# Attention's first step loaded inside the inputs stage, last parts stored during attention, one buffer for padded values

### What does this kernel compute?

```python
x = x + 0.5 * moe_ffn(_layernorm(x))
x = x + _L0_attn_ref(_layernorm(x), Wq, Wk, Wv, Wo)      # the stage of the change
x = x + 0.5 * moe_ffn(_layernorm(x))
...

def _L0_attn_ref(x, Wq, Wk, Wv, Wo):
    ...
    q = (x @ Wq).reshape(B, T, H, Dh)
    k = (x @ Wk).reshape(B, T, H, Dh)
    v = (x @ Wv).reshape(B, T, H, Dh)
    scores = jnp.einsum('bthd,bshd->bhts', q, k)
    mask = jnp.tril(jnp.ones((T, T), dtype=scores.dtype))
    scores = scores * mask
    attn = jax.nn.softmax(scores / T ** 0.5, axis=-1)
    out = jnp.einsum('bhts,bshd->bthd', attn, v).reshape(B, T, H * Dh)
    return out @ Wo
```

### What does the change do?

Parts of the odd batches, padded v, and the stacks and v of attention's even steps become buffers that outlive the first block. Padded v has one buffer instead of two, and keeping the v of chunk c waits for the store of chunk c-1. Step 0 is loaded in the first block, ahead of chunk 3's stores and once the stores of batch 0 and of the v of chunks 0 to 2 have landed. The first block ends without waiting for the last batch's parts and v to land; `attention` waits for that on the queue before it loads step 1. Stacks of the odd steps, their v, `inv_wide` and `out_n` lie in the room of parts and padded v, and the three weights lie in it at the start.

```diff
--- before.py
+++ after.py
@@ -1152,7 +1152,17 @@
             chunk(CHUNKS - 1, 1, last=True)
 
 
-def attention_inputs(nc, tag, x, w, const, qk_parts, v_rows):
+def load_half(sp, qk_parts, stacks, b, g, half, here):
+
+    cols = slice(half * 512, (half + 1) * 512)
+    for which, stack in enumerate(stacks):
+        rows = qk_parts[which, b, g * GH:(g + 1) * GH, :, cols]
+        for row, part, n in RUNS[which]:
+            sp.dma_start(stack[row * DH:(row + n) * DH, :, cols],
+                         rows[:, part * DH:(part + n) * DH, :].rearrange("h r t -> r h t")).then_inc(here, 16)
+
+
+def attention_inputs(nc, tag, x, w, const, qk_parts, v_rows, kept):
 
     with ExitStack() as ctx:
         ctx.enter_context(nc.cleanup_on_exit())
@@ -1167,7 +1177,8 @@
             return nc.alloc_semaphore(f"{tag}_{name}")
 
         TQ = 4
-        weight = {n: sb(n, list(w[n].shape)) for n in w}
+        room = kept["parts"][:, :, :, :].rearrange("p m r t -> p (m r t)")
+        weight = {n: room[:, 2 * KD * D * k:2 * KD * D * (k + 1)].bitcast(F32).rearrange("p (k d) -> p k d", k=KD) for k, n in enumerate(w)}
         xn = sb("xn", [P, CT, D])
         weight_hi = {n: sb(n + "_hi", list(w[n].shape), R32) for n in w}
         weight_lo = {n: sb(n + "_lo", list(w[n].shape), R32) for n in w}
@@ -1177,8 +1188,8 @@
         mean_var = sb("mean_var", [P, CT, 2])
         var_eps = sb("var_eps", [P, CT])
         rstd = sb("rstd", [P, CT])
-        parts = sb("parts", [P, 2, TQ, 3, 2 * CH], BF16)
-        v_pad = sb("v_pad", [P, 2, CT, HEADS, 2 * DH])
+        parts = [sb("parts", [P, TQ, 3, 2 * CH], BF16), kept["parts"]]
+        v_pad = kept["v_pad"]
 
         half = psum("half", [P, 2, CH])
         qk = psum("qk", [P, 4, CH])
@@ -1204,12 +1215,12 @@
         s_parts = sem("parts_ready")
         s_pad = sem("v_kept")
         s_pads = sem("v_pad_set")
-        s_st = [[sem(f"parts_stored_{m}_{par}") for m in range(TQ)] for par in ("even", "odd")]
-        s_vst = [sem("v_stored_even"), sem("v_stored_odd")]
+        s_st = [[sem(f"parts_stored_{m}_even") for m in range(TQ)], kept["parts_stored"]]
+        s_vst = kept["v_stored"]
 
         def part_of(c, m, r):
 
-            return parts[:, c // 2 % 2, m, r, c % 2 * CH:(c % 2 + 1) * CH]
+            return parts[c // 2 % 2][:, m, r, c % 2 * CH:(c % 2 + 1) * CH]
 
         def tiles(c, t, n=1):
             return slice(c * CT + t, c * CT + t + n) if isinstance(c, int) else bass.ds(c * CT + t, n)
@@ -1288,7 +1299,7 @@
                 pool.tensor_tensor(xn[:, :, :], xn[:, :, :], wide(rstd[:, :]), ALU.mult).then_inc(s_xn, 1)
 
             inverse(0)
-            pool.memset(v_pad[:, :, :, :, :], 1.0).then_inc(s_pads, 1)
+            pool.memset(v_pad[:, :, :, :], 1.0).then_inc(s_pads, 1)
             for n, name in enumerate(("wq", "wk", "wv")):
                 if name == "wv":
                     norm_apply(1)
@@ -1317,9 +1328,9 @@
 
             def keep_v(c, par, r):
                 act.wait_ge(s_v, 2 * c + r + 1)
-                if not (isinstance(c, int) and c <= 1):
-                    act.wait_ge(s_vst[par], 16 * (c // 2))
-                act.activation(v_pad[:, par, 2 * r:2 * r + 2, :, 0:DH],
+                if c:
+                    act.wait_ge(s_vst, 16 * c)
+                act.activation(v_pad[:, 2 * r:2 * r + 2, :, 0:DH],
                                v_ps[:, r, :, :].rearrange("p a (h d) -> p a h d", d=DH), ACT.Copy).then_inc(s_pad, 1)
 
             def chunk(c, par, first=False, last=False):
@@ -1411,20 +1422,29 @@
                     sp.wait_ge(s_parts, c * TQ + m + 1)
                     for r in range(PARTS):
                         here = qk_parts[m // 2, c // 2, (m % 2) * P // DH:(m % 2 + 1) * P // DH, r * DH:(r + 1) * DH, :]
-                        sp.dma_start(here, parts[:, c // 2 % 2, m, r, :]).then_inc(s_st[c // 2 % 2][m], 16)
+                        sp.dma_start(here, parts[c // 2 % 2][:, m, r, :]).then_inc(s_st[c // 2 % 2][m], 16)
                 sp.wait_ge(s_pad, 2 * c + 2)
                 sp.dma_start(rows[:, tiles(c, 0, CT), :],
-                             v_pad[:, par, :, :, :].rearrange("p t h d -> p t (h d)")).then_inc(s_vst[par], 16)
+                             v_pad[:, :, :, :].rearrange("p t h d -> p t (h d)")).then_inc(s_vst, 16)
+
+            def load_first_step():
+                for m in range(TQ):
+                    sp.wait_ge(s_st[0][m], 16 * PARTS)
+                sp.wait_ge(s_vst, 16 * 3)
+                for half in range(2):
+                    load_half(sp, qk_parts, kept["stacks"], 0, 0, half, kept["loaded"])
+                sp.dma_start(kept["v_group"][:, :, :], rows[:, 0:BT, 0:P]).then_inc(kept["loaded"], 16)
 
             for c in range(CHUNKS):
+                if c == 3:
+                    load_first_step()
                 chunk(c, c % 2)
-            for par in range(2):
-                for m in range(TQ):
-                    sp.wait_ge(s_st[par][m], 16 * PARTS * CHUNKS // 4)
-                sp.wait_ge(s_vst[par], 16 * CHUNKS // 2)
-
-
-def attention(nc, tag, x, w, const, qk_parts, v_rows, den_rows):
+            for m in range(TQ):
+                sp.wait_ge(s_st[0][m], 16 * PARTS * CHUNKS // 4)
+            sp.wait_ge(kept["loaded"], 16 * (2 * sum(map(len, RUNS)) + 1))
+
+
+def attention(nc, tag, x, w, const, qk_parts, v_rows, den_rows, kept):
 
 
 
@@ -1448,9 +1468,10 @@
 
         STEPS = B * HG
         HALF = 512
-        qs = [sb(f"q_stack{i}", [QK_ROWS + M_ROWS, GH, T], BF16) for i in range(2)]
-        ks = [sb(f"k_stack{i}", [QK_ROWS + M_ROWS, GH, T], BF16) for i in range(2)]
-        vg = [sb(f"v_group{i}", [P, BT, P]) for i in range(2)]
+        room = kept["parts"][:, :, :, :].rearrange("p m r t -> p (m r t)")
+        qs, ks = ([kept["stacks"][which], room[0:QK_ROWS + M_ROWS, which * GH * T:(which + 1) * GH * T].rearrange("p (h t) -> p h t", h=GH)]
+                  for which in range(2))
+        vg = [kept["v_group"], kept["v_pad"][:, 0:CT // 2, :, :].rearrange("p a h d -> p (a h d)").rearrange("p (n f) -> p n f", n=BT)]
         probs = sb("probs", [P, 2, GH, T])
         max_of = sb("max_of", [P, 2, GH, BT])
         max_half = sb("max_half", [P, GH * BT])
@@ -1465,8 +1486,7 @@
         out_raw = sb("out_raw", [P, T])
         den = sb("den", [P, GH * BT])
         inv = sb("inv", [P, GH * BT])
-        inv_wide = sb("inv_wide", [P, T])
-        out_n = sb("out_n", [P, T])
+        inv_wide, out_n = (room[:, (2 * GH + 2 * n) * T:(2 * GH + 2 * n + 2) * T].bitcast(F32) for n in range(2))
 
         a_ps = psum("a", [P, 2, HALF])
         b_ps = psum("b", [P, 3, HALF])
@@ -1497,6 +1517,7 @@
 
         s_ld = [sem(f"half{half}_loaded_{par}") for par in ("even", "odd") for half in range(2)]
         s_ldv = [sem("v_loaded_even"), sem("v_loaded_odd")]
+        s_room = sem("parts_of_inputs_stored")
         s_vm = sem("v_masked_tile_ready")
         s_ones = sem("constants_set")
         s_floor = sem("maxima_floor_set")
@@ -1561,12 +1582,7 @@
 
             def load(it, par, half):
 
-                b, g = it // HG, it % HG
-                for which, stack in ((0, qs), (1, ks)):
-                    here = qk_parts[which, b, g * GH:(g + 1) * GH, :, half * HALF:(half + 1) * HALF]
-                    for row, part, n in RUNS[which]:
-                        sp.dma_start(stack[par][row * DH:(row + n) * DH, :, half * HALF:(half + 1) * HALF],
-                                     here[:, part * DH:(part + n) * DH, :].rearrange("h r t -> r h t")).then_inc(s_ld[2 * par + half], 16)
+                load_half(sp, qk_parts, (qs[par], ks[par]), it // HG, it % HG, half, s_ld[2 * par + half])
 
             def load_v(it, par):
                 b, g = it // HG, it % HG
@@ -1607,10 +1623,16 @@
                     load(it + 2, par, 1)
                     load_v(it + 2, par)
 
-            for it in range(2):
-                for half in range(2):
-                    load(it, it, half)
-                load_v(it, it)
+            for half in range(2):
+                sp.sem_inc(s_ld[half], 16 * sum(map(len, RUNS)))
+            sp.sem_inc(s_ldv[0], 16)
+            for s_stored in kept["parts_stored"]:
+                sp.wait_ge(s_stored, 16 * PARTS * CHUNKS // 4)
+            sp.wait_ge(kept["v_stored"], 16 * CHUNKS)
+            sp.sem_inc(s_room, 1)
+            for half in range(2):
+                load(1, 1, half)
+            load_v(1, 1)
             max_rows(0, 0)
             for it in range(STEPS):
                 step(it, it % 2)
@@ -1659,6 +1681,8 @@
             pool.memset(masked_out[:, T - 1:T], 0.0).then_inc(s_ones, 1)
             for i in range(2):
                 pool.wait_ge(s_ones, 1 + i)
+                if i == 1:
+                    pool.wait_ge(s_room, 1)
                 pool.memset(ks[i][QK_ROWS:QK_ROWS + M_ROWS, :, :], -1.0).then_inc(s_ones, 1)
             pool.wait_ge(s_ones, 3)
             step(0, first=True)
@@ -2583,8 +2607,18 @@
```

(14 more changed lines are left out.)

### Where does the old version spend its time?

How to read it: one execution, slowest core, us unless ns; L and a number is a source line. 1 busy time by engine, 2 the same in 40 slices (tenths; PEclk the granted TensorE clock), 3 DMA queues, 4 the chain that set the end, 5 groups by cost and what they waited for, 6 DMA issues and landing times. The chain is left out here.

```text
span 2803.3 us, 42644 instructions
## 1 busy us (share of the span) xinstructions
PE 2530.5 (90%) x12828; PEld 1644.3 (59%) x12828; DVE 1996.6 (71%) x3959; ACT 1420.1 (51%) x2662; POOL 875.4 (31%) x813
## 2 busy tenths in 40 slices
PE   6999988599999999699999799997888888789999
PEld 5888867244444444378888677774333333267776
DVE  5666657477777777156665587784999999868776
ACT  3232325166666666323232476664555555357665
POOL 1010114123323333201010121211999989721120
PEclk9999989599999999799999799997989989889999
DMA  5212116523232222031212110111323222111121
GB/s 165 66 48 69 45 49 232 129 51 79 66 77 70 76 66 58 17 122 47 71 43 75 32 61 31 61 61 45 88 89 86 88 86 88 43 61 61 53 76 53
DMA packets 145157, 202.08 MB, mean 72 GB/s; under 512 B 22977, under 2 KB 73089, under 8 KB 144769
## 3 DMA queue, kind: packets, MB, share of 16 engines
q1 hardware_dynamic: 145024, 200.51, 23.9%
HBM read 173.28 MB, written 26.77 MB: 71 GB/s over the span
## 5 line engine op out<-in xcount | busy, mean ns | idle before, releaser
L1754 DVE TENSOR_REDUCE a_max_of<-a_a 128x1 f32<-128x512 f32 (+3 forms) x608 | 382.9, 660 | 139.3 <-PE a_a L1833 83.5
L1682 ACT ACTIVATE a_probs<-a_b 128x512 f32<-128x512 f32 (+3 forms) x768 | 334.8, 498 | 145.0 <-PE a_b L1845 113.0
L2413 PE MATMUL a_y<-a_hc,w_ident 128*128 128x512 f32 x512 | 305.5, 697 | 33.2 <-POOL a_hc L2238 31.4
L2238 POOL TENSOR_TENSOR a_hc<-a_h,a_c_ring 128x512 f32<-128x512 f32 x256 | 324.3, 1276 | 24.2 <-DVE a_h L2152 14.0
L773 DVE SCALAR_TENSOR_TENSOR a_hid<-a_u,a_gelu_b,a_gate_bc 128x512 f32<-128x512 f32 x320 | 237.0, 744 | 125.4 <-ACT a_u L969 94.5
L376 ACT ACTIVATE a_silu<-a_x 128x512 f32<-128x512 f32 x160 | 95.5, 598 | 455.3 <-PE a_x L466 455.3
L233 DVE TENSOR_TENSOR a_prod<-a_silu,a_x 128x512 f32<-128x512 f32 x160 | 110.0, 688 | 233.0 <-PE a_x L472 226.7
L969 ACT ACTIVATE a_u<-a_u,w_f_b 128x512 f32<-128x512 f32 x336 | 219.9, 656 | 103.6 <-PE a_u L1074 102.2
L1829 PE MATMUL a_a<-a_k_stack,a_q_stack 96*128 96x512 bf16 (+3 forms) x768 | 236.2, 346 | 39.7 <-DMA a_k_stack<-qk_parts 24.9
L1633 POOL TENSOR_SCALAR_AFFINE_SELECT a_probs<-a_probs 128x512 f32<-128x512 f32 x128 | 81.6, 638 | 410.4 <-ACT a_probs L1682 410.4
L1845 PE MATMUL a_b<-a_q_stack,a_k_stack 99*128 99x512 bf16 (+3 forms) x768 | 198.7, 333 | 11.2 <-ACT a_probs L1682 7.3
(11 more groups left out here) (276 smaller groups left out, 6176.1 us busy)
## 6 DMA issues: line engine op xcount, KB each, us to landing
a_gate_bc<-gate_rows SPq DMA_DIRECT2D x288, 256.0 KB, 3.7
a_c_ring<-c_rows SPq DMA_DIRECT2D x128, 256.0 KB, 3.2
qk_parts<-a1i_parts SPq DMA_DIRECT2D x48, 256.0 KB
v_rows<-a1i_v_pad SPq DMA_DIRECT2D x8, 1024.0 KB, 8.1
a_v_group<-v_rows SPq DMA_DIRECT2D x16, 512.0 KB, 4.3
a_inv_wide<-den_rows SPq DMA_DIRECT2D x64, 128.0 KB
a_b_ring<-c_rows SPq DMA_DIRECT2D x32, 256.0 KB, 4.0
a_q_stack<-qk_parts SPq DMA_DIRECT2D x32, 192.0 KB, 2.9
```

What stands on the lines that cost most here:

```text
L1682: act.activation(probs[:, j % 2, h, lo:hi], b_ps[:, n % 3, lo % HALF:(hi - 1) % HALF + 1], ACT.Exp, scale=float(T) ** -0.5).then_inc(s_exp, 1)
L1754: dve.tensor_reduce(max_of[:, lo // HALF, heads[0]:heads[-1] + 1, i], a_ps[:, n % 2, 0:len(heads) * (hi - lo)].rearrange("p (h k) -> p h k ...
L2238: pool.tensor_tensor(hc[:, s % 4, :], h[:, s % 4, :], c_ring[:, i % RING, :], ALU.mult).then_inc(s_hc, 1)
L2413: pe.matmul(y_ps[:, m, :], const["ident"][:, :], hc[:, s % 4, :], start=False, stop=(s >= SLOTS - 2)).then_inc(s_y, 1)
```

### What were the times without the change?

| | us |
|---|---|
| median of 3 runs | 2806.24 |
| lowest and highest | 2800.28, 2806.78 |
| the profiled execution, its own time | 2805.03 |
| span of the profile | 2803.3 |
| busy in the span: TensorE (PE) | 2530.5 (90%) |
| busy: VectorE (DVE) | 1996.6 (71%) |
| busy: ScalarE (ACT) | 1420.1 (51%) |
| busy: GpSimd (POOL) | 875.4 (31%) |
| mean granted TensorE clock | 0.941 of full speed |

### What was expected?

The prediction took the SyncE queue to set the end of the inputs stage. Stops of 25.6 us less 12 us gained before the first score made 14 us slower: 2820 us likeliest, range 2803 to 2833 us.

### Faster or slower?

The kernel needs nearly the same time, 0.3% more.

| | before | after |
|---|---|---|
| median, us | 2806.24 (11 runs, 2800.28 to 2815.85) | 2815.01 (11 runs, 2811.80 to 2818.96) |
| span of the profile, us | 2803.3 | 2815.1 |
| mean granted TensorE clock | 0.941 | 0.939 |
| first score of attention, us | 519.84 | 527.68 |
| first row maxima ready on ScalarE, us | 550.23 | 558.04 |

The changed kernel is slower: ratio 1.003, 95% interval 1.002 to 1.004, or 8.8 us between the medians. The inputs stage begins at the same time in both traces (its first layer norm statistics at 396.19 us before, 396.33 after).

What follows compares the result with a forecast made beforehand.

Steps and rivals of the forecast that it cites:

- the joint: Passage from the inputs stage's last v store to attention's first score; removing the landing wait and loads there gains 12 us.
- Stops of ScalarE: Keeping v of chunks 2, 4 and 6 waits for the previous v store: 4, 16 and some 5 us, about 25 together.
- The 8.1 us from issue to landing: Inputs stage: chunk 1's v store, issued at 439.62 us, lands 8.1 us later, at 447.7, after chunk 2 wants the buffer.
- the 464 of the forecast: SyncE queue: chunk 3's stores run from 464 to 478 us, after chunk 2's v lands and 7 us of early loads.
- Stops pass through to the last stores: End of the inputs stage: chunk 7's stores begin at 517 us instead of 491.38 and are issued by 532.
- the way in which the forecast said it could come out faster: ScalarE and TensorE catch up through pipeline slack, only the 12 us gain remains, giving 2794 us; chance of faster 0.12.
- 507.5, the time of the forecast if nothing else moved: Attention's first score follows the issue of the last v store at about 507.5 us instead of 519.84: 12 us gained.
- The sum, +14 us: Whole change: 25.6 us of delay less 12 us gained makes 14 us slower, first score near 534 us.

### Why was the prediction right: the stops of the single v buffer outweighed the joint?

The main cause is the single buffer for padded v. In the kernel before with that edit alone the time went from 2805.8 to 2815.4 us (ratio 1.0034, 1.0022 to 1.0047), as much as the whole change (8.8 us, 1.003). With two buffers and the last stores still landing during attention, but no early load, it was 2806.4 us against 2805.0 (1.0006, 0.9993 to 1.0018).

The single buffer is enough for the loss, but two buffers are not enough to take it away from the changed kernel. With two buffers and the early load kept, the kernel took 2813.6 and 2811.5 us in two runs, against 2805.8 and 2805.0 beside them. The two costs don't add up: with one buffer the time is the same with the early load (2815.0 us) and without it (2814.9).

Point by point:

- **Stops of ScalarE, forecast about 25 us from 4, 16 and 5.** The forecast took the store of an odd chunk's v to stand behind twelve stores of parts, and ScalarE to stop in its list until it had landed. The trace after shows it before the v of chunks 2, 4 and 6: 4.17, 13.43 and 3.27 us, together 20.9. Mechanism and places were right; the term was 4.7 us too large. The 8.1 us from issue to landing held for the stores behind twelve of parts, which landed after 8.0, 8.4 and 7.4 us. It did not hold for the store of an even chunk's v, which is issued alone: chunk 2's landed after 4.3 us. So chunk 3's stores began at 459.3 us instead of the 464 of the forecast, and the second stop was 13.4 us instead of 16.
- **Stops pass through to the last stores, forecast to begin at 517 us.** They began at 510.95 instead of 491.38: 19.6 us of shift for 20.9 us of stops. No slack in the pipeline took them up, so the way in which the forecast said it could come out faster did not happen. The 6 us of error are the 4.7 above and some 1.5 us by which ScalarE's first keeping of v came earlier (420.42 against 421.98). That is a gain of the single buffer which the forecast left out: GpSimd fills it with ones ahead of the split of the weights, and half the buffer took it 1.80 us instead of 3.51.
- **12 us gained at the joint.** From the issue of the last v store to the first score it was 14.5 us before and 2.7 after: 11.8 gained, as forecast. But it isn't a free gain that could be had by dropping the bad part. With one buffer the early load lengthens the second stop from 3.1 to 13.4 us, since it holds chunk 3's stores back from 450.90 us (the changed kernel with step 0 loaded at attention's start) to 459.29; the first score comes at 527.7 us with it and at 529.2 without, and the time is the same. With two buffers the first score came at 520.7 and 522.8 us in two traces, not at 507.5, the time of the forecast if nothing else moved: each of the last two groups of twelve stores of parts took 18.6 to 21.7 us to issue, where they took 13.5 and 13.9 before. Why they slow down is not shown. A queue without a gap is not the whole reason, as without the early load the last twelve still took 17.6 us, behind a gap. The forecast's saving and the delay that pays for it are one thing, and the net is nothing or a loss.
- **The deferred landing** without the early load is worth little: 1.5 us with one buffer from the issue of the last v store to the first score, 0.5 with two. Loads issued at attention's start came behind the last stores (4.0 and 4.4 us to issue three of them, against 1.32), and the first score still came after 25.5 us of idle TensorE with one buffer, 28.1 with two.
- **The sum, +14 us; measured +8.8.** At the first score the traces differ by 7.8 us: 19.6 lost less 11.8 gained. The two terms that missed are the size of the stops and their start. Behind the first score the work is the same, apart from the places of some buffers and the time of step 1's loads, and the traces drift there: the changed kernel's was 4.1 us behind at the last attention step (1123.19 against 1119.14 us) and 11.8 at the end of the span, in an execution 1.9 us above its median. How much of the 8.8 us arises there is open.

Where the time went in each variant, by the first score and by the medians:

| kernel | v buffers | early load | first score, us | ratio |
|---|---|---|---|---|
| before | 2 | no | 519.84 | 1 |
| one buffer alone | 1 | no | 531.10 | 1.0034 |
| + last stores land in attention | 1 | no | 529.16 | 1.0032 |
| the whole change | 1 | yes | 527.68 | 1.003 |
| the change with two buffers | 2 | yes | 520.71, 522.79 | 1.0026, 1.0019 |
| the same without the early load | 2 | no | 523.84 | 1.0006 |

The first scores are of one execution each, whose stage began between 396.1 and 397.5 us; the last row's execution took 2813.91 us, the slowest of its twelve. The ratio is the better witness there. Left open: why the two-buffer kernel with the early load is 0.2% slower than the kernel before although its first score comes within 3 us. Each of its two traces has two attention steps, behind the first, that are 3 to 5 us longer than the others, and every other trace has one or none, but two executions don't show that this belongs to the kernel.

### What carries over to other kernels?

A second buffer is needed where the store that frees the first stands behind other work in an in-order queue: compute when each store is issued and not only how long it takes, and compare with the time at which the next write wants the buffer. Before loading early on a queue, add up what it issues in a period: here 15.2 us in every 21.7 for the stores alone, and 22.4 with the 7.2 us of loads. Ask what stands behind the load: with two buffers and the early load the last v store was still issued 12.7 us later than before. Judge a gain at a joint between stages together with the delay that buys it.

### What did the hardware show that I had not expected?

**A second queue made the stores slower.** With the v stores moved from SyncE's queue to ScalarE's and nothing else, the kernel took 2822.7 us instead of 2805.9 (1.0066). Between 440 and 480 us it moved 192 to 198 GB/s where it had moved 245 to 248, and a v store landed after 12.4 us instead of 8.1. The Trainium skill, "DMA: Bandwidth & Descriptors", section "Issuing engines are not separate DMA queues", says that DMAs started by either engine run on the same 16 DMA engines and interleave, and that starting them from several engines saves only the time of issuing. The trace agrees that no bandwidth is gained; here a fifth of it was lost. Why it was lost, no run separates.

**Single attention steps are 3 to 5 us longer when TensorE's clock falls.** A step takes 37.3 or 37.7 us; the one from 704.16 to 744.73 us in the kernel before took 40.6. Its windows:
```profile
704.00:710.00 6.00, 4.84 (x44) 2.00 (x40) 4.12 (x7) 3.06 (x9) 2.83 (x3) 1.00 0.40 90
710.00:715.00 5.00, 5.00 (x23) 2.20 (x22) 2.48 (x4) 4.12 (x9) 0.82 (x2) 0.55 0.69 162
715.00:720.00 5.00, 4.92 (x31) 2.49 (x31) 2.77 (x5) 2.83 (x8) 0.00 (x0) 0.77 0.02 3
720.00:745.00 25.00, 24.86 (x183) 11.61 (x180) 19.28 (x37) 16.23 (x40) 8.61 (x9) 1.00 0.22 53
```
The granted clock is near its lower level (1.2 of 2.4 GHz) for most of 710 to 715 us and back at full behind 720. TensorE had been busy for 4.84 of the 6 us ahead of the fall. The same place one step earlier, at the full clock and with the same DMA share, has 37 matmuls instead of 23:
```profile
672.50:677.50 5.00, 5.00 (x37) 2.34 (x33) 3.53 (x6) 4.91 (x12) 0.99 (x2) 1.00 0.69 195
```
The trace after has no such step, the others none to two. That is a scatter of a few us between executions, as large as the effect studied, and the reason why medians of many executions and marks inside the stage had to be read together.
